# Second half of the tokens: first layers spread over the experts' slots, shared sum joined at expert 11, last expert in two banks, two stores

## The chip, the cores and the metric

The kernel runs on the 8 cores of one Trainium2 chip. Each core computes one batch entry of 512 tokens with 128 features; all weights are on every core, and the cores do not talk to each other. The metric is the device time in microseconds of the slowest core. The kernel before takes 133.93 us, the median of three runs (133.31, 133.93 and 134.25). All arrays are float32.

## The reference

One block of attention and one of experts, each with a layer norm before and after it and a residual sum:

```
x = x + layernorm(attention(layernorm(x), w_qkv, w_out))
x = x + layernorm(ffn(layernorm(x), ...))
```

The attention has 8 heads of 128 ("castle" attention: besides queries, keys and values there is a second set, `qu`, `ku`, `vu`, whose sigmoid scores above the diagonal form a term that is taken off the scores). The change touches only the second block:

```
shared = relu(xt @ sW1 + sb1) @ sW2 + sb2
probs  = softmax(xt @ router_W + router_b)          # 15 experts
cw     = probs where among the top 3 of the token, else 0
h      = relu(einsum('nd,edh->neh', xt, eW1) + eb1)
ye     = einsum('neh,ehd->ned', h, eW2) + eb2
ffn    = shared + einsum('ned,ne->nd', ye, cw)
```

Every expert is computed for every token, and its output is weighed with `cw`, which is 0 for 12 of 15 experts.

## The kernel before, in words

The 512 tokens are four tiles of 128, and `HALVES` cuts them into two halves of two tiles. Attention is worked in eight units of heads and tiles; the first half of the tokens is done three units before the last, so that its expert block is started inside the last unit. From about 104 us the program is the list `FFN_STEPS`, made by `ffn_steps()`: tuples of a stage, a half and an expert. Every engine walks the same list and does its own share of each step, in that order; semaphores alone join them. No scheduler moves anything.

For one half (256 tokens) and one expert two steps matter:

- `hidden`, the first layer: three TensorE matmuls of 128x256 in a split of high and low parts (lines 497 to 499) into one of three PSUM banks (`HID_BANK`), then bias and relu on ScalarE (line 989) into the buffer `hidden`, which shares its memory with `vu`.
- `expert`, the second layer: two matmuls of 128x128 in full float32, one for each tile (line 746; the profile counts each as two, so an expert has four), into one of three banks in turn (`YE_BANK`: banks 6, 7 and 0). A bank may be written again only after its last expert was taken out of it (`ye_added` or `ye_weighed`). Most experts are taken out by VectorE, which adds weight times output to `ffn` (line 1352, or 1344 for the first one of a half): its "own" experts. Those in the table `SHARED` are weighed by ScalarE instead (line 1001, into `weighed`) and added by GpSimd into `shared` (line 449), which started as the gated bias and the shared expert.

At the step `add_shared` VectorE joins the two sums (line 1365). `finish` then takes the layer norm of `ffn`: sums (1094), their combination (1102), variance (1105), the inverse root as a power on GpSimd (396), the subtraction of the mean (1375) while that runs, and for the second half the result on VectorE (1381). For the first half GpSimd makes the result (457, 461) behind the second half's expert 0 (`MAKE_RESULT`). SyncE stores each half when it is ready (359).

The second half's 16 first layers are one queue: the shared expert first, then experts 0 to 14. Seven go behind the first half's experts 8 to 14. The other nine, those of experts 6 to 14, go one ahead of each of the second half's experts 0 to 8; `slot` is used below for the place of one expert in this list. Experts 9 to 14 then come without a first layer beside them.

```
    for e in range(E):
        if hidden:
            steps.append(hidden.pop(0))
        steps.append(("expert", 1, e))
```

Of the kernel before, what the change touches and what calls it, by code (L numbers as in the profile page):

```python
# [37 lines left out]
HALVES = [(0, NT // 2), (NT // 2, NT)]  # L38
# [71 lines left out]


HID_LAG = 8
ADD_SHARED = 13
MAKE_RESULT = 0

SHARED = [(0, 1, 4, 7, 10), (1, 4, 7, 10)]


def ffn_steps():

    after_hidden = {6: [("top_gates", 0)], 7: [("att_tokens", 1)], 8: [("att_stats", 1)], 9: [("att_normalise", 1)],
                    10: [("x1_stats", 1)], 11: [("gates_turned", 0)], 13: [("gate_bias", 0)]}
    after_expert = {0: [("x1_normalise", 1)], 3: [("x1_turned", 1)], 7: [("logits", 1)],
                    9: [("exp_gates", 1), ("gates", 1)], 10: [("top_gates", 1)], 12: [("add_shared", 0)],
                    13: [("gates_turned", 1)], 14: [("gate_bias", 1)]}
    steps = [("att_moved", 1, 0)]
    for e in range(EARLY_HIDDEN, E):
        steps.append(("hidden", 0, e))
        steps += [(stage, n, 0) for stage, n in after_hidden.get(e, [])]

    hidden = [("hidden", 1, e) for e in [E, *range(E)]]
    for e in range(E):
        steps.append(("expert", 0, e))
        steps += [(stage, n, 0) for stage, n in after_expert.get(e, [])]
        if e >= HID_LAG:
            steps.append(hidden.pop(0))
    steps.append(("finish", 0, 0))
    for e in range(E):
        if hidden:
            steps.append(hidden.pop(0))  # L140
        steps.append(("expert", 1, e))
        if e == MAKE_RESULT:
            steps.append(("result", 0, 0))
        if e == ADD_SHARED:
            steps.append(("add_shared", 1, 0))
    return steps + [("finish", 1, 0)]


# [8 lines left out]
EXPERT_ORDER = [(n, e) for stage, n, e in FFN_STEPS if stage == "expert"]  # L157
SHARED_ORDER = [(n, e) for n, e in EXPERT_ORDER if e in SHARED[n]]
OWN_ORDER = [(n, e) for n, e in EXPERT_ORDER if e not in SHARED[n]]
HALF_TILES = NT // 2  # L160
# [3 lines left out]
def tile(t, to=None):  # L164
    return slice(t * P, (t + 1 if to is None else to) * P)


def castle_moe(nc, x, w_qkv, w_out, router_w, router_b, s_w1, s_b1, s_w2, s_b2, e_w1, e_b1, e_w2, e_b2, out):
    ALU, ACT, AX = mybir.AluOpType, mybir.ActivationFunctionType, mybir.AxisListType
    ctx = ExitStack()  # L170
    with ctx:
# [59 lines left out]
        w2 = sb("w2", [P, EA, D])  # L231
# [34 lines left out]
        VALUES_A = [0, 2, 4, 5, 6, 7, 15]  # L266
        HID_BANK = [b_la, *b_rows]
        YE_BANK = [*b_pt, b_att]
        b_tokens = [b_pt[1], b_q]
        b_tail = [b_u, b_q]  # L270

        def value_bank(k):
# [7 lines left out]
            row_made row_maxed row_exped inv_made row_normed pt_made pt_hi pt_moved att_made att_moved atok_made  # L280
            stats_made mv_made var_made rstd_made att_normed x1_ready x1n_ready yt_made yhi_made ylo_made y_joined
            logits_made logits_shifted gates_exped route_step cw_ready
            cwt_made cwt_moved bias_made bias_moved hid_made hid_ready ye_made ye_added ye_weighed shared_added shared_joined ffn_normed ffn_centred result_ready""".split()
        s = {n: ctx.enter_context(nc.semaphore(n)) for n in names + ["w_" + n for n in QKVS]}

        def p_blocks(dst, src, u, slots):
# [51 lines left out]
        @block.sync  # L338
        def _(sp):
            sp.dma_start(x_in[:, :, :], xv).then_inc(s["x_loaded"], 16)  # L340
            for n in order[0:2] + ["vu"] + order[2:]:
                sp.dma_start(w_raw[n], w_qkv[:, QKVS[n] * 1024:(QKVS[n] + 1) * 1024]).then_inc(s["w_" + n], 16)
            sp.dma_start(wo_raw[:, :, :], w_out.rearrange("(h p) n -> p h n", p=P)).then_inc(s["wo_loaded"], 16)
            sp.dma_start(w1_raw[:, 0:E, :], e_w1.rearrange("e d n -> d e n")).then_inc(s["ffn_loaded"], 16)
            sp.dma_start(w1_raw[:, E, :], s_w1).then_inc(s["ffn_loaded"], 16)
            sp.dma_start(w2[:, 0:E, :], e_w2.rearrange("e d n -> d e n")).then_inc(s["ffn_loaded"], 16)
            sp.dma_start(w2[:, E, :], s_w2).then_inc(s["ffn_loaded"], 16)

            sp.wait_ge(s["pads_made"], 2)
            sp.dma_start(b1_raw[0:E, :], e_b1).then_inc(s["ffn_loaded"], 16)  # L350
            sp.dma_start(b1_raw[E:EA, :], s_b1.rearrange("(a n) -> a n", a=1)).then_inc(s["ffn_loaded"], 16)
            sp.dma_start(b2[0:E, :], e_b2).then_inc(s["ffn_loaded"], 16)
            sp.dma_start(b2[E:EA, :], s_b2.rearrange("(a n) -> a n", a=1)).then_inc(s["ffn_loaded"], 16)
            sp.dma_start(rw[:, 0:E], router_w).then_inc(s["ffn_loaded"], 16)
            sp.dma_start(rb[:, :], router_b.partition_broadcast(P)).then_inc(s["rb_loaded"], 16)
            for n, (lo, hi) in enumerate(HALVES):

                sp.wait_ge(s["result_ready"], n + 1)
                sp.dma_start(ov[:, lo:hi, :], result[:, lo:hi, :]).then_inc(s["stored"], 16)

            sp.wait_ge(s["stored"], 16 * len(HALVES))


        @block.gpsimd
# [128 lines left out]
        def _(pe):  # L493
            mm = nc.tensor.matmul
# [239 lines left out]
            def output_layer(n, e):  # L734
                lo, hi = HALVES[n]
                k = EXPERT_ORDER.index((n, e))

                pe.wait_ge(s["hid_ready"], HIDDEN_ORDER.index((n, e)) + 1)
                if k >= len(YE_BANK):
                    before = EXPERT_ORDER[k - len(YE_BANK)]  # L740
                    if before in SHARED_ORDER:
                        pe.wait_ge(s["ye_weighed"], HALF_TILES * (SHARED_ORDER.index(before) + 1))
                    else:
                        pe.wait_ge(s["ye_added"], HALF_TILES * (OWN_ORDER.index(before) + 1))
                for t in range(hi - lo):
                    last = mm(YE_BANK[k % len(YE_BANK)][:, tile(t)], hidden[:, e, tile(t)], w2[:, e, :], start=True, stop=True)  # L746
                last.then_inc(s["ye_made"], 1)
# [120 lines left out]
        def _(act):  # L868
# [141 lines left out]
            def ffn_step(stage, n, e):  # L1010
                if stage == "att_moved":
                    att_moved(n)
                elif stage == "x1_turned":
                    y_high(n)
                elif stage == "exp_gates":
                    exp_gates(n)
                elif stage == "gates_turned":
                    move_gates(n)
                elif stage == "hidden":
                    relu(n, e)  # L1020
                elif stage == "gate_bias":
                    move_bias(n)
                elif stage == "expert" and e in SHARED[n]:
                    weigh_expert(n, e)
# [52 lines left out]

            for todo in LAST_UNIT_STEPS[-1] + FFN_STEPS:
                ffn_step(*todo)


        @block.vector
        def _(dve):
# [248 lines left out]
            def add_expert(n, e):  # L1332
                lo, hi = HALVES[n]
                k, ye = OWN_ORDER.index((n, e)), EXPERT_ORDER.index((n, e))
                first = k == 0 or OWN_ORDER[k - 1][0] != n
                if first:

                    dve.wait_ge(s["cw_ready"], n + 1)

                dve.wait_ge(s["ye_made"], ye + 1)  # L1340
                for t in range(lo, hi):
                    made, weight = YE_BANK[ye % len(YE_BANK)][:, tile(t - lo)], cw[:, t, e:e + 1]
                    if first:
                        last = v.tensor_scalar(ffn[:, t, :], made, weight, None, ALU.mult)
                    else:

                        if joined and joined[-1] == (n, done[0]):

                            dve.wait_ge(s["shared_joined"], t + 1)
                        else:  # L1350
                            wait_added(n, t)
                        last = v.scalar_tensor_tensor(ffn[:, t, :], made, weight, ffn[:, t, :], ALU.mult, ALU.add)  # L1352
                    last.then_inc(s["ye_added"], 1)
# [14 lines left out]
            def finish(n):  # L1368

                lo, hi = HALVES[n]  # L1370
                row_sums(ffn_tile, lo, hi, lambda t: wait_added(n, t))
                row_variances(lo, hi)
                if n:
                    for t in range(lo, hi):
                        last = v.tensor_scalar(normed[:, t, :], ffn[:, t, :], mv[:, t, 0:1], None, ALU.subtract)
                    last.then_inc(s["ffn_centred"], 1)

                    dve.wait_ge(s["ffn_centred"], 1)
                    dve.wait_ge(s["rstd_made"], norms[0])
                    for t in range(lo, hi):  # L1380
                        last = v.scalar_tensor_tensor(result[:, t, :], normed[:, t, :], rstd[:, t:t + 1], x1[:, t, :], ALU.mult, ALU.add)
                    last.then_inc(s["result_ready"], 1)


            joined, done = [], [0]
# [104 lines left out]
```

## Time and profile before

| | before |
|---|---|
| runs (us) | 134.25, 133.93, 133.31; median 133.93 |
| profiled execution (us) | 133.96 |
| its span, slowest core (core 1) | 132.2 |
| spans of the eight cores | 130.3 to 132.2 |
| busy: TensorE, VectorE, ScalarE, GpSimd | 92%, 70%, 67%, 39% |
| instructions | 2599 |

The span is the time from the first to the last instruction of a core; what the device time has beyond it lies before and after. Busy shares are averages over the whole span. A line number is a line of the kernel before. TensorE's matmuls are pipelined and their ends are modelled, so neighbouring matmuls overlap in the rows. In rows of a timeline the first number is the start, the second the time from the start of the first to the end of the last instruction of the row, `xN` their number, and the bracket gives the idle time ahead of the row and who ended it.

### The profile page before, as it was taken

How to read it: one execution, taken by the hardware profiler on the slowest of the kernel's cores; microseconds unless marked ns; L12 is line 12 of the kernel's file. 1: busy time of each engine (PE TensorE's matmuls, PEld its weight loads, DVE VectorE, ACT ScalarE, POOL GpSimd, SP SyncE). 2: the span in 40 equal slices, each digit the busy share in tenths (PEclk: the TensorE clock that was granted, in tenths of full speed). 3: DMA queues.
4: the chain of work that ended last, by engine and by line, in shares of the span. 5: the costliest groups of instructions: out<-in, count | busy, mean ns of one | idle time of the engine just before them, and what ended most of it. 6: DMA issues, size and time to landing. Idle time of an engine off the chain costs nothing.

```text
span 132.2 us, 2599 instructions; the slowest of 8 cores (130.3 to 132.2 us)
## 1 busy us (share of the span) xinstructions
PE 121.2 (92%) x897; PEld 115.0 (87%) x897; DVE 93.2 (70%) x308; ACT 88.5 (67%) x233; POOL 51.6 (39%) x85
## 2 busy tenths in 40 slices
PE   6629999999999999999999999999999999999920
PEld 6529979988898999999999989998999999999920
DVE  0423697608687889767788789899772698965591
ACT  3003846588867899879795895865968857577600
POOL 6300300340124556547555475516501273258320
PEclk9999999999999999999999999999999999999996
DMA  4799995800000000000000000000000000001001
GB/s 94 134 280 328 298 300 153 246 5 0 0 7 2 0 0 0 5 0 0 0 0 7 0 0 2 0 5 0 2 0 0 5 0 0 0 0 40 7 0 40
DMA packets 7501, 6.49 MB, mean 49 GB/s; under 512 B 544, under 2 KB 6720, under 8 KB 7488
## 3 DMA queue, kind: packets, MB, share of 16 engines
q1 hardware_dynamic: 7488, 6.32, 17.5%
q8 instruction: 7, 0.11, 0.4%
q14 instruction: 6, 0.05, 0.1%
HBM read 6.06 MB, written 0.26 MB: 48 GB/s over the span
## 4 chain that ended last, share of the span: by engine, by line
PE 81%; DMA 6%; DVE 4%; issue 3%; ACT 2%; POOLq 1%; POOL 1%; SPq 0%; DVEq 0%; ACTq 0%
PE bank L497 15%; PE bank L499 15%; PE bank L498 15%; PE bank L746 9%; PE bank L589 6%; DMA work<-in_w_qkv 6%; PE bank L558 5%; PE bank L775 3%; PE bank L792 3%; PE bank L605 2%; DVE wu_lo L1131 2%; PE bank L546 1%; PE bank L568 1%; DVE work L1186 1%; PE bank L714 1%
## 5 line engine op out<-in xcount | busy, mean ns | idle before, releaser
L411 POOL TENSOR_SCALAR work<-work,row_inv 128x512 f32<-128x512 f32 (+3 forms) x32 | 16.9, 533 | 16.8 <-DVE row_inv L1194 16.8
L915 ACT ACTIVATE work<-work,neg_max 128x512 f32<-128x512 f32 (+3 forms) x32 | 17.7, 556 | 8.3 <-DVE neg_max L1186 8.3
L746 PE MATMUL bank<-w,vu 128*128 128x128 f32 x120 | 16.9, 278 | 0.0
L989 ACT ACTIVATE vu<-bank,b 128x256 f32<-128x256 f32 x32 | 14.2, 475 | 4.0 <-PE bank L499 3.9
L1186 DVE CUSTOM_DVE_ANT_0 work<-bank,work 128x512 f32<-128x512 f32 (+3 forms) x32 | 14.9, 482 | 1.8 <-POOL work L402 1.5
L746 PEld LDWEIGHTS bank<-w,vu 128*128 128x128 f32 x120 | 15.2, 191 | 0.2
L1352 DVE SCALAR_TENSOR_TENSOR late<-bank,qu_t,late 128x128 f32<-128x128 f32 x38 | 10.9, 343 | 3.7 <-PE bank L746 3.6
L396 POOL TENSOR_TENSOR rstd<-var_eps,half_power 128x2 f32<-128x2 f32 (+1 forms) x7 | 5.3, 753 | 20.1 <-DVE var_eps L1105 20.0
L1131 DVE TENSOR_TENSOR p_lo<-bank,p_hi 128x384 fp32r<-128x384 f32 (+2 forms) x26 | 12.2, 491 | 1.1 <-ACT p_hi L927 1.0
L589 PE MATMUL bank<-ident,work 128*128 128x128 f32 x80 | 11.7, 275 | 0.0
L402 POOL TENSOR_SCALAR_AFFINE_SELECT work<-work 128x512 f32<-128x512 f32 x8 | 5.1, 637 | 16.4 <-DVE work L1177 16.4
L927 ACT ACTIVATE p_hi<-bank 128x384 fp32r<-128x384 f32 (+2 forms) x26 | 10.8, 455 | 0.5 <-PE bank L589 0.3
L497 PE MATMUL bank<-qu_hi,w_lo 128*128 128x256 f32 x32 | 10.9, 339 | 0.0
L1029 ACT ACTIVATE work<-bank 128x512 f32<-128x512 f32 x5 | 3.0, 601 | 10.3 <-PE bank L775 10.3
L589 PEld LDWEIGHTS bank<-ident,work 128*128 128x128 f32 x80 | 9.3, 142 | 0.5 <-DVE q_lo L1131 0.3
L497 PE MATMUL bank<-p_hi,vp_lo 128*128 128x256 f32 (+2 forms) x30 | 9.7, 322 | 0.0
L497 PE MATMUL bank<-xn_hi,q_lo 128*128 128x512 f32 (+2 forms) x24 | 9.4, 390 | 0.0
L498 PE MATMUL bank<-qu_lo,w_hi 128*128 128x256 f32 x32 | 9.0, 280 | 0.0
L1131 DVE TENSOR_TENSOR q_lo<-bank,q_hi 128x256 fp32r<-128x256 f32 (+2 forms) x8 | 4.4, 555 | 6.4 <-ACT q_hi L897 6.4
L499 PE MATMUL bank<-qu_hi,w_hi 128*128 128x256 f32 x32 | 8.9, 279 | 0.0
L499 PE MATMUL bank<-p_hi,vp_hi 128*128 128x256 f32 (+2 forms) x30 | 8.8, 293 | 0.0
L449 POOL TENSOR_TENSOR late<-late 128x256 f32<-128x256 f32 x9 | 6.6, 729 | 5.6 <-ACT late L1001 5.5
(165 smaller groups left out, 378.1 us busy)
## 6 DMA issues: line engine op xcount, KB each, us to landing
vu<-in_w_qkv SPq DMA_DIRECT2D x4, 512.0 KB, 11.1
work<-in_w_qkv SPq DMA_DIRECT2D x2, 512.0 KB, 8.7
late<-in_eW SPq DMA_DIRECT2D x1, 960.0 KB
w<-in_eW SPq DMA_DIRECT2D x1, 960.0 KB
late<-in_w_out SPq DMA_DIRECT2D x1, 512.0 KB, 14.7
x_in<-in_x SPq DMA_DIRECT2D x1, 256.0 KB, 3.2
out<-late SPq DMA_DIRECT2D x2, 128.0 KB, 1.8
late<-in_sW SPq DMA_DIRECT2D x1, 64.0 KB
```

Of the source, the lines that this page charges most:

```text
L411: g.tensor_scalar(probs(u, c), probs(u, c), row_inv[:, c:c + 1], 1.0, ALU.mult, ALU.mult).then_inc(s["row_normed"], 1)
L497: mm(dst, a_lo, c_hi, start=start, stop=False, skip_group_check=skip)
L498: mm(dst, a_hi, c_lo, start=False, stop=False, skip_group_check=skip)
L499: return mm(dst, a_hi, c_hi, start=False, stop=stop, skip_group_check=skip)
L589: last = nc.tensor.transpose(p_bank(u, g)[:, at:at + P], probs(u, c)[:, tile(j)], ident[:, :])
L746: last = mm(YE_BANK[k % len(YE_BANK)][:, tile(t)], hidden[:, e, tile(t)], w2[:, e, :], start=True, stop=True)
L915: a(probs(u, c), probs(u, c), ACT.Exp, bias=neg_max[:, c:c + 1], scale=-1.0, accum_out=row_sum[:, c:c + 1]).then_inc(s["row_exped"], 1)
L927: last = a(dst, src, ACT.Copy)
L989: a(hidden[:, e, 0:w], HID_BANK[k % len(HID_BANK)][:, 0:w], ACT.Relu, bias=b1[:, e:e + 1]).then_inc(s["hid_ready"], 1)
L1131: return v.tensor_tensor(dst, src, hi.bitcast(F32), ALU.subtract)
L1186: v.tensor_tensor_reduce(out=probs(u, c), in0=row_place(u, n), in1=neg_silu[u % 2][:, c, S - w:S], scale=-1.0, scalar=BIG, op0=ALU.add, op ...
L1352: last = v.scalar_tensor_tensor(ffn[:, t, :], made, weight, ffn[:, t, :], ALU.mult, ALU.add)
```

## The change

Four edits, all for the second half of the tokens (tiles 2 and 3):

1. `HID_SLOTS`: the nine first layers (experts 6 to 14) go ahead of the experts 1, 2, 3, 5, 6, 8, 9, 10 and 11 instead of ahead of 0 to 8.
2. `SHARED[1]` is (1, 4, 6, 8) instead of (1, 4, 7, 10): ScalarE and GpSimd take experts 6 and 8, VectorE takes 7 and 10. The shared sum is joined behind expert 11 (`ADD_SHARED`) instead of 13.
3. The last expert (14) is written into two other banks, one tile each (`LAST_BANK`: banks 2 and 1), with a semaphore for each tile (`last_ye`), and VectorE waits for each tile apart.
4. The result of each tile raises `tile_ready`. The first of the two tiles is stored by SyncE, the second by ScalarE's queue; before, SyncE stored both in one transfer of 128 KB.

```diff
-ADD_SHARED = 13
+ADD_SHARED = 11
 MAKE_RESULT = 0
-
-SHARED = [(0, 1, 4, 7, 10), (1, 4, 7, 10)]
+HID_SLOTS = [1, 2, 3, 5, 6, 8, 9, 10, 11]
+
+SHARED = [(0, 1, 4, 7, 10), (1, 4, 6, 8)]
...
     for e in range(E):
-        if hidden:
+        if e in HID_SLOTS:
             steps.append(hidden.pop(0))
         steps.append(("expert", 1, e))
...
+        LAST_BANK = [b_u, b_q]
...
-            for n, (lo, hi) in enumerate(HALVES):
-
-                sp.wait_ge(s["result_ready"], n + 1)
-                sp.dma_start(ov[:, lo:hi, :], result[:, lo:hi, :]).then_inc(s["stored"], 16)
-
-            sp.wait_ge(s["stored"], 16 * len(HALVES))
+            lo, hi = HALVES[0]
+
+            sp.wait_ge(s["result_ready"], 1)
+            sp.dma_start(ov[:, lo:hi, :], result[:, lo:hi, :]).then_inc(s["stored"], 16)
+            t = HALVES[1][0]
+
+            sp.wait_ge(s["tile_ready"], 1)
+            sp.dma_start(ov[:, t, :], result[:, t, :]).then_inc(s["stored"], 16)
+
+            sp.wait_ge(s["stored"], 16 * 3)
...
+                if (n, e) == EXPERT_ORDER[-1]:
+
+                    pe.wait_ge(s["bias_moved"], len(HALVES))
+                    for t, b in enumerate(LAST_BANK):
+                        mm(b[:, tile(t)], hidden[:, e, tile(t)], w2[:, e, :], start=True, stop=True).then_inc(s["last_ye"], 1)
+                    return
...
+            t = HALVES[1][1] - 1
+
+            act.wait_ge(s["tile_ready"], HALF_TILES)
+            act.dma_start(ov[:, t, :], result[:, t, :]).then_inc(s["stored"], 16)
...
-                dve.wait_ge(s["ye_made"], ye + 1)
+                final = (n, e) == EXPERT_ORDER[-1]
+                if not final:
+
+                    dve.wait_ge(s["ye_made"], ye + 1)
                 for t in range(lo, hi):
-                    made, weight = YE_BANK[ye % len(YE_BANK)][:, tile(t - lo)], cw[:, t, e:e + 1]
+                    if final:
+
+                        dve.wait_ge(s["last_ye"], t - lo + 1)
+                    bank_of = LAST_BANK[t - lo] if final else YE_BANK[ye % len(YE_BANK)]
+                    made, weight = bank_of[:, tile(t - lo)], cw[:, t, e:e + 1]
...
                     for t in range(lo, hi):
-                        last = v.scalar_tensor_tensor(result[:, t, :], normed[:, t, :], rstd[:, t:t + 1], x1[:, t, :], ALU.mult, ALU.add)
-                    last.then_inc(s["result_ready"], 1)
+                        v.scalar_tensor_tensor(result[:, t, :], normed[:, t, :], rstd[:, t:t + 1], x1[:, t, :], ALU.mult, ALU.add)\
+                            .then_inc(s["tile_ready"], 1)
```

TensorE, end of the program, before: from expert 7 of the second half (bank 7) over the last first layer to expert 11 (bank 0); behind it stand only experts 12, 13 and 14, in banks 6, 7 and 0.

```order
L746 MATMUL bank7<-w2,vu 128x128 x2
L497 MATMUL bank4<-qu_hi,w1_lo 128x256
L498 MATMUL bank4<-qu_lo,w1_hi 128x256
L499 MATMUL bank4<-qu_hi,w1_hi 128x256
L746 MATMUL bank0<-w2,vu 128x128 x2
L746 MATMUL bank6<-w2,vu 128x128 x2
L746 MATMUL bank7<-w2,vu 128x128 x2
```

The same in the changed kernel, from expert 10 (bank 7) to the end:

```order
L759 MATMUL bank7<-w2,vu 128x128 x2
L504 MATMUL bank4<-qu_hi,w1_lo 128x256
L505 MATMUL bank4<-qu_lo,w1_hi 128x256
L506 MATMUL bank4<-qu_hi,w1_hi 128x256
L759 MATMUL bank0<-w2,vu 128x128 x2
L759 MATMUL bank6<-w2,vu 128x128 x2
L759 MATMUL bank7<-w2,vu 128x128 x2
L756 MATMUL bank2<-w2,vu 128x128
L756 MATMUL bank1<-w2,vu 128x128
```

The first layer of expert 14 now stands ahead of expert 11 instead of ahead of expert 8, and expert 14 no longer uses the bank of expert 11.

VectorE, before: experts 11 (bank 0), 12 (bank 6) and 13 (bank 7), the join (`late<-late`), expert 14 (bank 0), and the first operation of the layer norm.

```order
L1352 SCALAR_TENSOR_TENSOR late<-bank0,qu_t,late 128x128 [waits ye_added,ye_made]
L1352 SCALAR_TENSOR_TENSOR late<-bank0,qu_t,late 128x128 [waits ye_added]
L1352 SCALAR_TENSOR_TENSOR late<-bank6,qu_t,late 128x128 [waits ye_added,ye_made]
L1352 SCALAR_TENSOR_TENSOR late<-bank6,qu_t,late 128x128 [waits ye_added]
L1352 SCALAR_TENSOR_TENSOR late<-bank7,qu_t,late 128x128 [waits ye_added,ye_made]
L1352 SCALAR_TENSOR_TENSOR late<-bank7,qu_t,late 128x128 [waits ye_added]
L1365 TENSOR_TENSOR late<-late 128x128 [waits ye_added,shared_added]
L1365 TENSOR_TENSOR late<-late 128x128 [waits ye_added]
L1352 SCALAR_TENSOR_TENSOR late<-bank0,qu_t,late 128x128 [waits shared_joined,ye_made]
L1352 SCALAR_TENSOR_TENSOR late<-bank0,qu_t,late 128x128 [waits shared_joined]
L1094 BN_STATS stats<-late 128x6 [waits ye_added] x2
```

The same experts in the changed kernel, with expert 14 in banks 2 and 1:

```order
L1376 SCALAR_TENSOR_TENSOR late<-bank0,qu_t,late 128x128 [waits ye_added,ye_made]
L1376 SCALAR_TENSOR_TENSOR late<-bank0,qu_t,late 128x128 [waits ye_added]
L1389 TENSOR_TENSOR late<-late 128x128 [waits ye_added,shared_added]
L1389 TENSOR_TENSOR late<-late 128x128 [waits ye_added]
L1376 SCALAR_TENSOR_TENSOR late<-bank6,qu_t,late 128x128 [waits shared_joined,ye_made]
L1376 SCALAR_TENSOR_TENSOR late<-bank6,qu_t,late 128x128 [waits shared_joined]
L1376 SCALAR_TENSOR_TENSOR late<-bank7,qu_t,late 128x128 [waits ye_added,ye_made]
L1376 SCALAR_TENSOR_TENSOR late<-bank7,qu_t,late 128x128 [waits ye_added]
L1376 SCALAR_TENSOR_TENSOR late<-bank2,qu_t,late 128x128 [waits ye_added,last_ye]
L1376 SCALAR_TENSOR_TENSOR late<-bank1,qu_t,late 128x128 [waits ye_added,last_ye]
L1111 BN_STATS stats<-late 128x6 [waits ye_added] x2
```

The number of operations from expert 11 to the layer norm is the same; the join moved from the fourth place to the second, and each tile of expert 14 has a wait of its own.

## Rows read from the trace of the kernel before

**Rows 1.** The view of the cores: span, mean granted TensorE clock.

```profile
core 1: 132.2 us, clock 0.991
...
die 0 (median of its cores): 131.8 us, clock 0.974
die 1 (median of its cores): 130.9 us, clock 0.976
```

**Rows 2.** The page: busy tenths in 40 equal slices of the span.

```profile
PE   6629999999999999999999999999999999999920
```

**Rows 3.** The chain of waits, 120 to 134 us: start, us, what.

```profile
123.12 1.35 PE bank L746 x12
...
124.50 0.37 ACT late L1001
...
125.26 0.73 POOL late L449
125.99 2.52 issue
```

**Rows 4.** The timeline of VectorE, second half's experts to the end.

```profile
118.81 0.61 DVE L1352 SCALAR_TENSOR_TENSOR late<-bank,qu_t,late 128x128 f32<-128x128 f32 x2 [0.92 <-PE bank L746]
...
123.61 1.13 DVE L1352 SCALAR_TENSOR_TENSOR late<-bank,qu_t,late 128x128 f32<-128x128 f32 x4 [0.99 <-PE bank L746]
125.08 1.64 DVE L1352 SCALAR_TENSOR_TENSOR late<-bank,qu_t,late 128x128 f32<-128x128 f32 x6 [0.35 <-PE bank L746]
126.65 0.48 DVE L1365 TENSOR_TENSOR late<-late 128x128 f32<-128x128 f32 x2
127.05 0.60 DVE L1352 SCALAR_TENSOR_TENSOR late<-bank,qu_t,late 128x128 f32<-128x128 f32 x2
127.57 0.47 DVE L1094 BATCH_NORM_STATS2 stats<-late 128x6 f32<-128x128 f32 x2
...
128.37 0.47 DVE L1375 TENSOR_SCALAR late<-late,mv 128x128 f32<-128x128 f32 x2
129.36 0.61 DVE L1381 SCALAR_TENSOR_TENSOR late<-late,rstd 128x128 f32<-128x128 f32 x2 [0.52 <-POOL rstd L396]
```

**Rows 5.** The timeline of TensorE around experts 0, 2 and 8.

```profile
116.21 0.28 PE L497 MATMUL bank<-qu_hi,w_lo 128*128 128x256 f32 x1
...
116.56 0.61 PE L746 MATMUL bank<-w,vu 128*128 128x128 f32 x4
...
117.36 0.61 PE L746 MATMUL bank<-w,vu 128*128 128x128 f32 x4
...
118.17 0.60 PE L746 MATMUL bank<-w,vu 128*128 128x128 f32 x4
...
122.96 3.56 PE L746 MATMUL bank<-w,vu 128*128 128x128 f32 x28
```

**Rows 6.** Timelines: TensorE at expert 11, ScalarE at expert 10, GpSimd.

```profile
124.36 0.68 PE L746 MATMUL bank<-w,vu 128*128 128x128 f32 x4
124.55 0.68 PE L746 MATMUL bank<-w,vu 128*128 128x128 f32 x4
...
124.50 0.63 ACT L1001 ACTIVATE late<-bank,qu_t 128x128 f32<-128x128 f32 x2 [0.70 <-PE bank L746]
...
121.19 0.73 POOL L449 TENSOR_TENSOR late<-late 128x256 f32<-128x256 f32 x1 [0.17 <-ACT late L1001]
```

**Rows 7.** SyncE's issue; a window over the store (last: GB/s); transfers: KB, us.

```profile
130.00 0.40 SPq L359 DMA_DIRECT2D out<-late  x1
...
130.90:131.45 0.55, 0.00 (x0) 0.00 (x0) 0.00 (x0) 0.00 (x0) 0.00 (x0) 0.50 0.79 231
...
x_in<-in_x SPq DMA_DIRECT2D x1, 256.0 KB, 3.2
out<-late SPq DMA_DIRECT2D x2, 128.0 KB, 1.8
...
rb<-in_router_b SPq DMA_DIRECT2D x1, 7.5 KB, 2.6
```

More of the change, by code:

```diff
@@ L145, in ffn_steps @@
             steps.append(("add_shared", 1, 0))
+    assert not hidden
     return steps + [("finish", 1, 0)]
@@ L282, in castle_moe @@
             logits_made logits_shifted gates_exped route_step cw_ready
-            cwt_made cwt_moved bias_made bias_moved hid_made hid_ready ye_made ye_added ye_weighed shared_added shared_joined ffn_normed ffn_centred result_ready""".split()
+            cwt_made cwt_moved bias_made bias_moved hid_made hid_ready ye_made ye_added ye_weighed shared_added shared_joined ffn_normed ffn_centred result_ready tile_ready last_ye""".split()
         s = {n: ctx.enter_context(nc.semaphore(n)) for n in names + ["w_" + n for n in QKVS]}
```

## The prediction

> **What bounds the kernel now.** I read the cores first: all eight lie within 1.9 us (130.3 to 132.2), core 1 ends last, neither die is held back in clock [rows 1]. The busy shares and the 40 slices come next: TensorE is above 90% busy until two slices from the end, and then it is empty [rows 2]. So the kernel is bound by TensorE almost to the end and by something else in the last 6 us. The order of the last waits tells by what. The chain view names ScalarE's weighing of expert 10, GpSimd's adding of it, and then 2.52 us of "issue" [rows 3]. That piece must be read against VectorE's own rows. VectorE runs without a gap from 125.08 to 128.84, so the late shared sum (ready at 125.99) held nobody: VectorE came to it at 126.65 [rows 3, 4]. The end is: expert 11's matmuls, a queue of VectorE work, one power on GpSimd, two result operations, one store.
>
> **Where TensorE stands when that queue begins.** In the second half each expert with a first layer beside it takes 0.80 us (116.56 to 117.36), an expert alone about 0.45 (12 matmuls in 1.35 us, four for an expert) and a first layer after another one 0.35 (116.21 to 116.56) [rows 3, 5]. TensorE therefore starts expert 8 at 122.96, and without a wait would start expert 11 three times 0.445 later, at 124.30. Its matmuls end 0.61 after their start and VectorE follows 0.04 after that (118.17 + 0.60 to 118.81), which gives 124.95 [rows 4, 5]. VectorE really starts expert 11 at 125.08 [rows 4]. The 0.13 between is a bank wait: expert 11 takes the bank of expert 8, which VectorE adds only from 123.61 and frees at 124.21, and TensorE's matmul at 124.36 stands where 124.30 was due, with 0.19 to the next one instead of 0.11 [rows 4, 6].
>
> **Part 1, the first layers spread.** The work of TensorE is the same: 9 first layers and 15 experts. Slots 0, 4 and 7 lose theirs, slots 9, 10 and 11 gain one. New starts: expert 0 at 116.21 (its first layer in front is gone), then 0.80 for each slot with a first layer and 0.445 for each without. That puts expert 3 at 118.61, expert 5 at 119.86, expert 8 at 121.90, expert 9 at 122.70, expert 10 at 123.50, and expert 11 at 116.21 + 9 × 0.80 + 2 × 0.445 = 124.30: exactly the unstalled start of before. Up to there the experts are earlier by 0.35 to 1.06, and each of them was followed by slack, so that buys nothing by itself. What it buys is the bank: expert 8's bank is freed by ScalarE at about 121.90 + 0.61 + 0.63 = 123.14 instead of 124.21, over 1 us before expert 11 needs it. The 0.13 goes. **Gain 0.13.** The lower bound is 0 (VectorE's start may have another cause), the upper one 0.13, since expert 11 has the same 11 experts and 9 first layers ahead of it.
>
> **Part 2, the shared set (1, 4, 6, 8), joined at expert 11.** VectorE still adds 11 experts. Expert 9 and 10 come at 123.35 and 124.15 and take 0.52 each (six operations 0.26 apart in 1.64 us [rows 4]), so it is free at 124.67 and idle until 124.95. Then comes what came before, in another order: expert 11 (0.52), the join (126.65 to 127.05, 0.40), experts 12, 13 and 14 (1.56), together 2.48 [rows 4]. The row sums start at 124.95 + 2.48 = 127.43 against 127.57. The join is moved ahead of two experts but still lies behind expert 11, inside the queue, so its 0.40 is saved by nobody; that is why this part costs and gives nothing. Its new wait is for GpSimd. Expert 8 is weighed until 123.14 and added 0.12 later in 0.73 us (rows of expert 10: 124.50 + 0.63, then 125.26 + 0.73 [rows 3, 6]), done at 124.0, and needed at 125.47. The slack is 1.4 us. GpSimd before that is held by the first half's result and then by the adds of experts 1 and 4 until 121.92 [rows 6], and expert 6, weighed at about 121.9, is done at 122.8. ScalarE loses the weighing of expert 10 behind the last first layer. A first layer's result is read an expert's slot or more later; the tightest is expert 14's, made by 124.3, passed by ScalarE in 0.48, used at 125.6.
>
> **Part 3, expert 14 in two banks.** TensorE reaches expert 14 at 125.64 and ends its first tile near 126.1, its second at 126.25. VectorE comes to it at 124.95 + 0.52 + 0.40 + 1.04 = 126.91. Both are 0.7 us early, so neither the free banks nor the wait by tile moves the end: **0**. Two semaphores in front of an operation are nothing new; those of before had two in front of each expert's first tile, at the same 0.26 spacing [rows 4].
>
> **Part 4, two stores.** From the end of the last result operation (129.97) the store is issued at 130.00, takes 0.40 on SyncE's queue, moves its bytes from about 130.9 to 131.45 and lands 1.8 after the issue, at 131.8 [rows 7]. Now tile 2 goes out when its own operation ends, 0.26 earlier, with 64 KB from SyncE, and tile 3 from ScalarE's queue with 64 KB at 130.00. I take the end as set by the second one. Its start is unchanged; it has half of the bytes. In the 0.55 us window over the transfer 231 GB/s are moved, 127 KB of its 131; it begins a little inside that window, so I take 0.5 us for the whole and 0.25 for half, and the first tile's bytes, 0.26 us ahead, are just out of the way. **Gain 0.25**, as long as ScalarE issues as SyncE does. No row shows a store on ScalarE's queue. The bounds: a gain of 0.5 if only the fixed part were left, and a loss of 1.4 if the first transfer of a queue costs what the first one on SyncE's did (the input's, 3.2 us from issue to landing, against 1.8 [rows 7]). I take the value next to the stores' own rows, since they have the same direction, shape of row and time in the kernel.
>
> The Trainium skill's page "DMA: Bandwidth & Descriptors", section "Issuing engines are not separate DMA queues", speaks against this part: issuing from several engines saves only the sequencer's time to initiate. Here that would be at most the 0.40 us row of the issue, and nothing in bytes; my sum does not use it.
>
> **Sum.** 0.13 + 0 + 0 + 0.25 = 0.38 less. The profiled execution took 133.96 us for a span of 132.2, and 0.38 off is 133.58. It stands 0.03 above the median of 133.93, so the forecast is **133.55 us**, 0.3% less. About 1% (1.34 us) is what a measurement of this kernel tells from no change, so this counts as the same.
>
> **Rivals.**
> (a) *The stores do not shorten, and the bank wait stays.* If issue to landing is a fixed 1.8 whatever the bytes, the last store issued at 130.00 lands where it did. In favour: both 128 KB stores need 1.8 to 1.9, and a load of only 7.5 KB needed 2.6 [rows 7]. Against: the bytes are visibly 0.5 us of it. With the bank's 0.13 also lost: 133.9. The Trainium skill's page "DMA: Bandwidth & Descriptors", section "Anatomy of one DMA — SWDGE (gpsimd) path", puts most of a transfer at a constant 2.0 us and the rest at bytes over 436 GB/s; by that the half store saves an estimated 0.15 us, and the time would be 133.65.
> (b) *Slower: the first transfer on ScalarE's queue.* The end waits for all three stores. If the store on a queue not used so far lands after 3.2 us, as the input did, it lands at 133.2 instead of 131.8. With Part 1 kept: +1.4 - 0.13 = +1.3, giving 135.2. It decides from the point where ScalarE's store takes over 1.93 us (1.80 + 0.13). For it: no row shows that queue at all. Against: the input is read, is twice as large and lies at the start of the program, when nothing had run yet [rows 7].
> (c) *Faster by more: VectorE's queue dissolves.* If the earlier experts let the last ones be added as they come, the sums would start just behind expert 14's second tile: 126.25 + 0.04 + 0.34 = 126.6 instead of 127.57, and with the store's 0.25 the time would be 132.7. Against: no expert from 11 on comes earlier, 2.48 us of VectorE work stand behind expert 11, and TensorE needs only 1.3 for the same stretch.
> (d) *The join waits.* If GpSimd were 1.4 us later than worked out, VectorE would wait in the middle of its queue. Each further 1 us would give 1 us. Nothing in [rows 6] makes it that late.
>
> **How the numbers follow.** Forecast 0.66, (a) 0.21, (b) 0.06, (c) 0.05, (d) 0.02. The unknown costs reach from 0.63 less (0.13 and 0.5) to nothing saved, which is 133.3 to 133.95. The three runs before spread from 133.31 to 134.25, so a median of three may lie 0.25 off; that gives 133.05 to 134.2, which takes in (a), and leaves (b), (d) and most of (c) out. Faster by over 1% (below 132.6) needs (c) and a little more: 0.04. Slower by over 1% (above 135.27) needs (b) at its bound or (d): 0.04. Within 1%: 0.92.
>
> **What the profile after would show.** TensorE: expert 0 before its neighbour's first layer, no matmul of expert 11 with 0.19 to the next. VectorE: expert 11 at about 124.95, no gap from there to the sums at 127.43, the join in its second place; row by row I allow 0.1 and compare on a core with the same length up to 116. GpSimd: last shared add done near 124.0. Stores: two issues 0.26 apart, the ScalarE one landing 1.55 after its issue. A gap ahead of the join proves (d) and the end of ScalarE's store later than 1.93 us proves (b). The prediction is wrong if VectorE is idle anywhere behind expert 11, or if the second landing comes 1.8 or more after its issue.

## The result, and the profile after

The changed kernel takes 133.77 us, the median of 20 runs; the kernel before took 134.09 us over 20 runs beside it. The ratio is 0.9972 with a 95% interval of 0.9962 to 0.9983: 0.28% or 0.37 us faster, which by the bound of 1% is "the same". The prediction was 0.38 us less. In some executions, two of these 20 among them, a pair of cores showed a lower granted clock (0.81 to 0.84) and the time was some 14 us longer; the ratios leave such executions out, which is in part why 0.37 is not the 0.32 between the two medians, and in such a profile only the other cores are read.

The page and the cores of the changed kernel, to be held against [rows 1, 2]. What is new in the page is queue q10, which carries ScalarE's store.

```profile
span 132.0 us, 2601 instructions; the slowest of 8 cores (129.8 to 132.0 us)
...
q1 hardware_dynamic: 7360, 6.26, 17.5%
...
q10 hardware_dynamic: 144, 0.07, 0.2%
...
core 3: 132.0 us, clock 0.969
```

Cores reach the expert block at different times, up to 2 us apart, so spans cannot show a tenth. The end of the program can: in every kernel below the cores agree within 0.02 us on how far VectorE's row sums start behind one anchor, the start of expert 5's first layer in the second half (115.77 in the kernel before, 115.91 here). All distances below are from that anchor; "tail" is from the start of the two result operations to the end of the span, where the span is given to 0.1 us, so it is a mean over the cores.

TensorE of the changed kernel, core 3 (start, us, what), against [rows 5, 6]:

```profile
115.91 0.37 PE L504 MATMUL bank<-qu_hi,w_lo 128*128 128x256 f32 x1
...
116.36 0.60 PE L759 MATMUL bank<-w,vu 128*128 128x128 f32 x4
...
124.45 1.50 PE L759 MATMUL bank<-w,vu 128*128 128x128 f32 x12
125.81 0.68 PE L756 MATMUL bank<-w,vu 128*128 128x128 f32 x4
```

Expert 0 stands directly behind expert 5's first layer (0.45 after the anchor, 0.79 before). Expert 11 starts at 124.45, distance 8.54: 124.30 - 115.77 = 8.53 was forecast, 124.36 (8.59) was the row before, followed by a step of 0.19. The 12 matmuls of experts 11 to 13 take 1.50; they run without a stop.

VectorE of the same core, against [rows 4]:

```profile
123.50 0.61 DVE L1376 SCALAR_TENSOR_TENSOR late<-bank,qu_t,late 128x128 f32<-128x128 f32 x2 [0.99 <-PE bank L759]
124.29 0.61 DVE L1376 SCALAR_TENSOR_TENSOR late<-bank,qu_t,late 128x128 f32<-128x128 f32 x2 [0.19 <-PE bank L759]
125.10 0.61 DVE L1376 SCALAR_TENSOR_TENSOR late<-bank,qu_t,late 128x128 f32<-128x128 f32 x2 [0.19 <-PE bank L759]
125.62 0.48 DVE L1389 TENSOR_TENSOR late<-late 128x128 f32<-128x128 f32 x2
126.02 1.64 DVE L1376 SCALAR_TENSOR_TENSOR late<-bank,qu_t,late 128x128 f32<-128x128 f32 x6
127.58 0.48 DVE L1111 BATCH_NORM_STATS2 stats<-late 128x6 f32<-128x128 f32 x2
...
129.37 0.61 DVE L1405 SCALAR_TENSOR_TENSOR late<-late,rstd 128x128 f32<-128x128 f32 x2 [0.52 <-POOL rstd L403]
```

The rows are experts 9, 10 and 11, the join, experts 12 to 14, the sums. VectorE waits for TensorE three times (0.99, 0.19, 0.19), last ahead of expert 11 at 9.19 (before 9.31), and then never again: 2.48 us later the sums start, at 11.67 (before 11.80). On the eight cores it is 11.65 to 11.67 against 11.79 to 11.80. The join ran inside the queue at 9.71. That is 0.13 to 0.14 of the gain.

GpSimd's last add and the two stores (SPq and ACTq are the issues; then the transfers with KB and us to landing; then windows over them, last column GB/s), against [rows 6, 7]:

```profile
123.45 0.73 POOL L456 TENSOR_TENSOR late<-late 128x256 f32<-128x256 f32 x1 [0.49 <-ACT late L1014]
...
129.75 0.34 SPq L366 DMA_DIRECT2D out<-late  x1
...
130.02 0.37 ACTq L1096 DMA_DIRECT2D out<-late  x1
...
out<-late SPq DMA_DIRECT2D x1, 64.0 KB, 1.6
out<-late ACTq DMA_DIRECT2D x1, 64.0 KB, 1.6
...
130.60:130.80 0.20, 0.00 (x0) 0.00 (x0) 0.00 (x0) 0.00 (x0) 0.00 (x0) 0.53 0.82 241
...
131.00:131.20 0.20, 0.00 (x0) 0.00 (x0) 0.00 (x0) 0.00 (x0) 0.00 (x0) 0.50 0.68 195
131.20:131.40 0.20, 0.00 (x0) 0.00 (x0) 0.00 (x0) 0.00 (x0) 0.00 (x0) 0.50 0.08 21
```

The shared sum is ready at 124.18, distance 8.27, 1.4 us ahead of its join. The stores are issued 0.27 apart, each lands 1.6 after its issue where one of 128 KB needed 1.8. The tail is 2.63 us on average (2.58 to 2.70), against 2.87 (2.83 to 2.92): 0.24 less. Most of the width of these two ranges is the rounding of the span. 0.13 and 0.24 add up to the measured 0.37, whose interval reaches from 0.23 to 0.51.

### The profile page after: what moved, and what is told of

It is laid out like the page before. It is cut to its first block, busy times and chain, and to the rows that moved or that the text cites. A ratio compares the mean times of both kernels' runs of the same rounds, so it can differ in the third digit from the quotient of the medians.

```text
span 132.0 us, 2601 instructions; the slowest of 8 cores (129.8 to 132.0 us)
## 1 busy us (share of the span) xinstructions
PE 120.8 (92%) x897; PEld 114.9 (87%) x897; DVE 93.2 (71%) x308; ACT 88.9 (67%) x233; POOL 51.7 (39%) x85
## 4 chain that ended last, share of the span: by engine, by line
PE 82%; DMA 6%; issue 4%; DVE 3%; ACT 1%; POOLq 1%; POOL 1%; SPq 0%; DVEq 0%
PE bank L504 15%; PE bank L506 15%; PE bank L505 15%; PE bank L759 8%; PE bank L596 6%; DMA work<-in_w_qkv 6%; PE bank L565 5%; PE bank L788 5%; PE bank L805 4%; PE bank L612 2%; PE bank L553 1%; PE bank L575 1%; DVE work L1203 1%; PE bank L721 1%; DVE xn L1132 1%
## 5 line engine op out<-in xcount | busy, mean ns | idle before, releaser
L759 PE MATMUL bank<-w,vu 128*128 128x128 f32 x116 | 16.4, 276 | 0.0
L759 PEld LDWEIGHTS bank<-w,vu 128*128 128x128 f32 x116 | 14.7, 191 | 0.2
L505 PE MATMUL bank<-p_lo,vp_hi 128*128 128x256 f32 (+2 forms) x30 | 8.7, 291 | 0.0
```

Source lines behind the costliest of these rows:

```text
L505: mm(dst, a_hi, c_lo, start=False, stop=False, skip_group_check=skip)
```

## The experiments

Distances in us from the anchor, means over the cores; numbers in brackets are the second half's shared experts.

| kernel | VectorE's expert 11 | row sums | TensorE ends | tail |
|---|---|---|---|---|
| before | 9.31 | 11.80 | 10.75 | 2.87 |
| changed | 9.18 | 11.66 | 10.57 | 2.63 |
| only the layers spread | 9.17 | 11.66 | 10.61 | 2.98 |
| only the shared set and join | 9.32 | 11.80 | 10.76 | 2.88 |
| only expert 14's banks | 9.31 | 11.78 | 10.69 | 2.91 |
| only the stores | 9.31 | 11.79 | 10.75 | 2.67 |
| own bank for expert 11 | 9.18 | 11.79 | 10.69 | 2.90 |
| own banks for 11 and 12 | 9.18 | 11.66 | 10.63 | 2.90 |
| changed, both stores on SyncE | 9.17 | 11.66 | 10.57 | 2.80 |
| changed, join at 9 | 9.23 | 11.30 | 10.62 | 2.67 |
| changed, (1, 4, 6), join at 8 | 9.17 | 11.25 | 10.56 | 2.65 |
| the same, layers ahead of 11 and 13 | 8.8 | 11.20 | 10.86 | 2.64 |
| the same, layers ahead of 11 and 12 | 8.8 | 11.18 | 10.48 | 2.66 |

The tails fall into groups by their stores alone: one store of 128 KB 2.87 to 2.98 (six kernels), one 64 KB store on each of two queues 2.63 to 2.67 (six kernels), both on one queue 2.80. The 2.98 is the widest single profile (2.86 to 3.13 by core): its store is that of the kernel before, and it landed after 1.8 to 2.1 us, on four of the eight cores after 1.9 or more. So a landing can be 0.2 us late in one execution without a change of kernel.

The four single edits and the own bank for expert 11 have no ratio of times; they are read in the trace alone. The others have a ratio to the kernel before.

### Each edit alone

The layers alone, on the kernel before:

```diff
+HID_SLOTS = [1, 2, 3, 5, 6, 8, 9, 10, 11]
...
-        if hidden:
+        if e in HID_SLOTS:
```

> Only the first layers are spread; shared set (1, 4, 7, 10), join at 13, banks and store as before. Measured in the trace from the start of expert 5's first layer (115.77 in the kernel before) to VectorE's expert 11 (9.31 before) and to the row sums (11.80 before). My theory: the bank of expert 8 is now freed 1 us early, so 9.18 and 11.67, and the store unchanged: 0.13 us less in all, 0.1%, at the edge of what is measurable. Rival 'the join's move made room in the queue': no change here, 9.31 and 11.80. Rival 'spreading alone delays the shared sum': expert 10 is weighed late and the join waits, the sums after 11.80.

VectorE of this kernel, core 2 (anchor 115.99):

```profile
125.16 1.64 DVE L1353 SCALAR_TENSOR_TENSOR late<-bank,qu_t,late 128x128 f32<-128x128 f32 x6 [0.99 <-PE bank L747]
126.72 0.48 DVE L1366 TENSOR_TENSOR late<-late 128x128 f32<-128x128 f32 x2
```

Experts 11, 12 and 13 from 9.17, the join at its old place, the sums at 11.65 to 11.67 on all cores. The whole gain ahead of the store is here.

The shared set and the join alone:

```diff
-ADD_SHARED = 13
+ADD_SHARED = 11
...
-SHARED = [(0, 1, 4, 7, 10), (1, 4, 7, 10)]
+SHARED = [(0, 1, 4, 7, 10), (1, 4, 6, 8)]
```

> Only the shared set (1, 4, 6, 8) and the join at expert 11; first layers, banks and store as before. My theory: nothing is won, and expert 8 now leaves its bank only when ScalarE, behind the last relu, has weighed it, about 0.2 later than VectorE did before, so expert 11 starts later: 9.4 to 9.5 to VectorE's expert 11 and 11.9 to 12.0 to the sums; the device time the same or up to 0.15 us longer. Rival 'the join's move is what pays': the sums at 11.67 and 0.13 us less.

VectorE, then ScalarE's weighing of expert 8, core 1 (anchor 116.18):

```profile
124.45 1.65 DVE L1352 SCALAR_TENSOR_TENSOR late<-bank,qu_t,late 128x128 f32<-128x128 f32 x6 [0.64 <-PE bank L746]
126.02 0.48 DVE L1365 TENSOR_TENSOR late<-late 128x128 f32<-128x128 f32 x2
126.42 1.64 DVE L1352 SCALAR_TENSOR_TENSOR late<-bank,qu_t,late 128x128 f32<-128x128 f32 x6
...
124.00 0.63 ACT L1001 ACTIVATE late<-bank,qu_t 128x128 f32<-128x128 f32 x2
```

Nothing is won, as expected; but nothing is lost either, where 0.1 to 0.2 was expected. ScalarE frees expert 8's bank at 8.45, the same moment at which VectorE did (8.44), and VectorE is itself busy with experts 9 and 10 (from 8.27) until expert 11's turn at 9.31. The join is paid in full wherever it stands in an unbroken queue.

The two banks alone (with one store behind both result tiles):

```diff
+        LAST_BANK = [b_u, b_q]
...
+                if (n, e) == EXPERT_ORDER[-1]:
...
+                    for t, b in enumerate(LAST_BANK):
+                        mm(b[:, tile(t)], hidden[:, e, tile(t)], w2[:, e, :], start=True, stop=True).then_inc(s["last_ye"], 1)
```

> Only expert 14 in two banks (and a semaphore for each result tile, with one store that waits for both). My theory: TensorE ends 0.1 to 0.2 us earlier, VectorE does not notice: 9.31 and 11.80 as before, time unchanged within 0.1%. Rival 'the last expert is what the tail waits for': the sums before 11.7.

TensorE ends at 10.69 instead of 10.75, where 0.1 to 0.2 was expected, and VectorE's sums move from 11.80 to 11.77 to 11.79, at most 0.03. TensorE gains little because the branch for expert 14 stands behind the wait for expert 11's bank, which is still there. VectorE comes to expert 14 at about 11.27 and finds it done for half a microsecond.

The stores alone:

```diff
-                sp.dma_start(ov[:, lo:hi, :], result[:, lo:hi, :]).then_inc(s["stored"], 16)
+            sp.dma_start(ov[:, t, :], result[:, t, :]).then_inc(s["stored"], 16)
...
+            act.dma_start(ov[:, t, :], result[:, t, :]).then_inc(s["stored"], 16)
```

> Only the two stores, the first tile from SyncE, the second from ScalarE's queue. My theory: the sums at 11.80 as before, the last landing 1.55 to 1.6 us after its issue instead of 1.8, 0.2 to 0.25 us less, 0.17%. Rival 'a fixed time whatever the bytes': landing at 1.8, no change. Rival 'ScalarE's queue is slower to start': over 1.8.

The sums at 11.78 to 11.80, both stores 1.6 to landing, the tail 2.67 (2.62 to 2.71): 0.20 less than before. A first transfer on ScalarE's queue costs nothing extra at the end of the program.

### Is it really the bank?

In the kernel before the bank of expert 8 is free at 124.21 and expert 11's matmul was due at 124.30, so by these two rows alone there would be no wait. But each matmul has a weight load ahead of it. These are the last load of expert 10 and the first of expert 11, core 1 of the kernel before:

```profile
124.08 0.19 PEld L746 LDWEIGHTS bank<-w,vu 128*128 128x128 f32 x1
124.33 0.19 PEld L746 LDWEIGHTS bank<-w,vu 128*128 128x128 f32 x1
```

Loads follow each other after 0.11 where nothing is waited for, so the second was due at 124.19, before the bank was free; it started 0.12 after the bank was free and 0.14 late, and that is the delay of VectorE's expert 11. In the changed kernel there is no such step ahead of expert 11.

One edit on the kernel before gives expert 11 a bank that nothing else uses by then, without moving a layer:

```diff
+        def ye_bank(n, e, k):
+            return b_u if (n, e) == (1, 11) else YE_BANK[k % len(YE_BANK)]
...
+                if (n, e) == (1, 11):
+                    pe.wait_ge(s["bias_moved"], len(HALVES))
-                if k >= len(YE_BANK):
+                elif k >= len(YE_BANK):
```

> The kernel before with one edit: expert 11 goes into bank 2, which nothing else uses by then, and so waits for no bank; order, join and store as before. It takes the bank wait away without moving a first layer. My theory: VectorE's expert 11 at 9.18 instead of 9.31 us behind the start of expert 5's first layer, the row sums at 11.66 instead of 11.80, as with the first layers spread. Rival 'VectorE's start is late for another cause, and spreading helped by its order': 9.31 and 11.80.

TensorE's expert 12 and VectorE from expert 11, core 3 (anchor 116.00):

```profile
125.11 0.68 PE L751 MATMUL bank<-w,vu 128*128 128x128 f32 x4
...
125.18 1.78 DVE L1357 SCALAR_TENSOR_TENSOR late<-bank,qu_t,late 128x128 f32<-128x128 f32 x6 [0.21 <-PE bank L751]
126.88 0.48 DVE L1370 TENSOR_TENSOR late<-late 128x128 f32<-128x128 f32 x2
127.28 0.60 DVE L1357 SCALAR_TENSOR_TENSOR late<-bank,qu_t,late 128x128 f32<-128x128 f32 x2
127.80 0.47 DVE L1099 BATCH_NORM_STATS2 stats<-late 128x6 f32<-128x128 f32 x2
```

Half a miss. Expert 11 came at 9.18, as expected, so its lateness was the bank; but the sums stayed at 11.79. The six operations that take 1.64 elsewhere take 1.78: the missing 0.14 is now ahead of expert 12, whose matmul starts at 9.11 where 8.99 was free, because its bank 6 is held by expert 9 (free at about 8.98, the weight load due at 8.87). So a second kernel gave both experts a bank of their own:

```diff
-            return b_u if (n, e) == (1, 11) else YE_BANK[k % len(YE_BANK)]
+            return {(1, 11): b_u, (1, 12): b_q}.get((n, e), YE_BANK[k % len(YE_BANK)])
```

> The kernel before with experts 11 and 12 in banks 2 and 1 of their own, nothing else. With a bank for expert 11 alone the same 0.13 came back one expert later: TensorE's expert 12 stood for bank 6 until VectorE had added expert 9. My theory, mended: both waits are one debt, because VectorE falls behind from expert 8 on and frees two banks late; with both banks free expert 11 starts on VectorE at 9.18, expert 12 at 9.70 behind it without a gap, and the sums at 11.66, as in the changed kernel. Rival 'the wait moves on to expert 13, whose bank ScalarE frees late too': a gap ahead of expert 13 and the sums at 11.80.

VectorE, core 6:

```profile
125.13 1.65 DVE L1357 SCALAR_TENSOR_TENSOR late<-bank,qu_t,late 128x128 f32<-128x128 f32 x6 [0.21 <-PE bank L751]
126.70 0.49 DVE L1370 TENSOR_TENSOR late<-late 128x128 f32<-128x128 f32 x2
```

The hole is gone, the sums start at 11.66, and the time is 0.9987 of before (0.9976 to 0.9997), 0.17 us, in the size of the 0.14 in the trace. Two bank waits in a row are what spreading the layers removed.

### What the store's gain consists of

```diff
-            act.wait_ge(s["tile_ready"], HALF_TILES)
-            act.dma_start(ov[:, t, :], result[:, t, :]).then_inc(s["stored"], 16)
...
+                sp.wait_ge(s["tile_ready"], t - HALVES[1][0] + 1)
+                sp.dma_start(ov[:, t, :], result[:, t, :]).then_inc(s["stored"], 16)
```

> The changed kernel with both tile stores from SyncE, none on ScalarE's queue. By the issues seen (0.34 each, the first 0.38 behind the start of the last result operations) the second is free at 0.75 where ScalarE issued at 0.64. My theory: the landing comes 1.6 after its issue, so the end is about 0.1 us later than in the changed kernel and still 0.1 earlier than with one store: 2.73 from the start of the result operations to the end of the span, where before had 2.87 and the changed kernel 2.63. Rival 'it is the second queue that pays, the bytes do not count': 2.87 or more.

The two issues on SyncE, core 4:

```profile
129.97 0.82 SPq L366 DMA_DIRECT2D out<-late  x2
```

The pair occupies SyncE's queue for 0.82, so the second is issued 0.12 later than ScalarE's was, and it lands 1.63 to 1.66 after its issue where ScalarE's landed after 1.59 to 1.62; the tail is 2.80 (2.77 to 2.85). Of the 0.24 that the stores give in the changed kernel, about 0.17 therefore hangs on the second queue, 0.12 of it by the later issue, and about 0.07 remains without it; that is less than the 0.2 by which a landing was late in one profile, so it stands on this one profile. The time is 0.9983 of before (0.9962 to 1.0004), which does not exclude no change. The rival "2.87 or more" falls, and the expected 2.73 was 0.07 too early.

### Where the next 0.4 us was

The changed kernel's VectorE has 0.99 us of idle time ahead of expert 9, and its join stands behind it. Two places were tried for the join, first with one number changed:

```diff
-ADD_SHARED = 11
+ADD_SHARED = 9
```

> The changed kernel with one number changed: the join behind expert 9 instead of 11, the shared set still (1, 4, 6, 8). GpSimd's add of expert 8 ends at 8.27 us behind the start of expert 5's first layer, VectorE is through with expert 9 at 8.11. My theory: the join waits 0.2 for GpSimd (8.3 to 8.7), then experts 10 (8.7), 11 (9.25), 12, 13 and 14 follow without a gap and the sums start at 11.3: 0.33 less than the changed kernel. So the join is hidden as soon as it stands ahead of the last idle time, and what is left of it is GpSimd's lateness. Rival 'the join costs its 0.40 wherever it stands': 11.66.

VectorE and GpSimd's last add, core 0 (anchor 116.18):

```profile
123.76 0.61 DVE L1376 SCALAR_TENSOR_TENSOR late<-bank,qu_t,late 128x128 f32<-128x128 f32 x2 [0.99 <-PE bank L759]
124.48 0.49 DVE L1389 TENSOR_TENSOR late<-late 128x128 f32<-128x128 f32 x2
124.89 2.67 DVE L1376 SCALAR_TENSOR_TENSOR late<-bank,qu_t,late 128x128 f32<-128x128 f32 x10
...
123.72 0.73 POOL L456 TENSOR_TENSOR late<-late 128x256 f32<-128x256 f32 x1 [0.48 <-ACT late L1014]
```

GpSimd ends at 124.45 and the join starts at 124.48, 0.2 behind the end of expert 9's turn. Then VectorE is busy to the end, with the sums at 11.30. The time is 0.9950 of before (0.9933 to 0.9967). Then with one shared expert less, so that the sum is ready earlier:

```diff
-ADD_SHARED = 11
+ADD_SHARED = 8
...
-SHARED = [(0, 1, 4, 7, 10), (1, 4, 6, 8)]
+SHARED = [(0, 1, 4, 7, 10), (1, 4, 6)]
```

> The changed kernel with the shared set (1, 4, 6) and the join behind expert 8; VectorE adds 12 experts instead of 11. In the changed kernel VectorE is idle for 0.99 us ahead of expert 9 and the shared sum of three experts is ready at 7.06 us behind the start of expert 5's first layer. My theory: the join (0.40) and expert 8 (0.52) fit in that gap, at 7.30 and 6.78, expert 11 still starts at 9.18, and 2.08 us instead of 2.48 stand behind it: the sums at 11.26, the device time 0.40 us less than the changed kernel, about 0.6% less than before. Rival 'the queue is as long as the work that VectorE has': the added expert costs 0.52, the sums at 11.66 or later. Rival 'TensorE's end decides': the sums not before its end plus 0.4, about 11.0.

VectorE, core 2 (anchor 116.21):

```profile
122.99 0.61 DVE L1376 SCALAR_TENSOR_TENSOR late<-bank,qu_t,late 128x128 f32<-128x128 f32 x2 [0.19 <-PE bank L759]
123.51 0.49 DVE L1389 TENSOR_TENSOR late<-late 128x128 f32<-128x128 f32 x2
123.91 1.29 DVE L1376 SCALAR_TENSOR_TENSOR late<-bank,qu_t,late 128x128 f32<-128x128 f32 x4
125.39 2.16 DVE L1376 SCALAR_TENSOR_TENSOR late<-bank,qu_t,late 128x128 f32<-128x128 f32 x8 [0.19 <-PE bank L759]
127.46 0.47 DVE L1111 BATCH_NORM_STATS2 stats<-late 128x6 f32<-128x128 f32 x2
```

VectorE does an expert more than in the changed kernel (12 instead of 11) and is through 0.41 us sooner: expert 8 and the join filled the gap, expert 11 comes at 9.18 as ever, and four experts without a join follow. The time is 0.9957 of before (0.9940 to 0.9974).

Last, the first layers of experts 13 and 14 were moved back, so that experts 10 to 12 come earlier:

```diff
-HID_SLOTS = [1, 2, 3, 5, 6, 8, 9, 10, 11]
+HID_SLOTS = [1, 2, 3, 5, 6, 8, 9, 11, 13]
```

> The kernel with the join in the gap, and the first layers of experts 13 and 14 one and two slots later (ahead of 11 and 13). Experts 10, 11 and 12 then come 0.35 us earlier, 13 and 14 as before. My theory, step by step in us behind the start of expert 5's first layer: expert 10 at 8.22 (behind expert 9), expert 11 at 8.83, expert 12 at 9.35, expert 13 at 10.08, expert 14 at 10.60, the sums at 11.12; 0.14 less than with the join in the gap alone, 0.54 less than the changed kernel. Rival 'expert 14's first layer now comes too late': TensorE waits for its relu, expert 14 after 10.7, and the gain is gone.

TensorE's experts 13 and 14, and ScalarE's relu of expert 14, core 3 (anchor 116.36):

```profile
125.78 0.61 PE L759 MATMUL bank<-w,vu 128*128 128x128 f32 x4
126.51 0.71 PE L756 MATMUL bank<-w,vu 128*128 128x128 f32 x4
...
125.98 0.47 ACT L1002 ACTIVATE vu<-bank,b 128x256 f32<-128x256 f32 x1 [0.78 <-PE bank L506]
```

The relu ends at 126.45 and expert 14 starts at 126.51, 10.15 instead of 9.88, so the sums come at 11.20 where 11.12 was expected: the rival took 0.08 of the 0.14. The time is 0.9950 of before (0.9931 to 0.9970). With `[1, 2, 3, 5, 6, 8, 9, 11, 12]`:

> The kernel with the join in the gap, the first layers of experts 13 and 14 ahead of experts 11 and 12 (one slot earlier for the last than in the run before). There TensorE's expert 14 waited for its relu and started at 10.15 instead of 9.88. My theory: the relu now ends at 9.75, expert 14 starts at 9.88 and TensorE ends at 10.57 again, but expert 12 comes 0.35 later; VectorE: expert 12 at 9.63, 13 at 10.15, 14 at 10.67, the sums at 11.19, where the join in the gap alone has 11.25. Rival 'the late relu was not what held expert 14': TensorE ends at 10.86 again.

```profile
125.97 0.61 PE L756 MATMUL bank<-w,vu 128*128 128x128 f32 x4
...
125.73 1.64 DVE L1376 SCALAR_TENSOR_TENSOR late<-bank,qu_t,late 128x128 f32<-128x128 f32 x6 [0.19 <-PE bank L759]
127.29 0.48 DVE L1111 BATCH_NORM_STATS2 stats<-late 128x6 f32<-128x128 f32 x2
```

These are TensorE's expert 14 and VectorE's experts 12 to 14 on core 4 (anchor 116.10). Expert 14 is in time again, the sums start at 11.17 to 11.19, the time is 0.9931 of before (0.9907 to 0.9955), from two runs. TensorE ended at 10.48, not at the expected 10.57: VectorE adds expert 11 from 8.82 here, so its bank no longer holds up expert 14. The intervals of the four kernels with the join ahead of expert 11 overlap; that the last is the best of them is shown by the trace alone, by 0.02, 0.07 and 0.12 us. All beat the kernel before, and by their distances the changed one by 0.36 to 0.48 us; only for the last of them do the intervals say so too (the changed kernel's reaches down to 0.9962).

## Why the prediction held, point by point

- *The end is expert 11 and a queue of VectorE work.* Shown: in the changed kernel and with the layers alone the sums start 2.48 us after its turn, and taking 0.40 of work out of that queue took 0.41 off the start of the sums.
- *Part 1, 0.13.* Measured 0.13 to 0.14, and by the layers alone. The reason given was incomplete: it named expert 8's bank only. The bank of expert 9 made a second wait behind it, which alone would have kept all of the 0.13, as the own bank for expert 11 showed. Nor did it say why a bank free at 124.21 delays a matmul due at 124.30: the weight load ahead of it, due at 124.19, waits for the bank, and the prediction took its 0.13 from VectorE's start, so the size was not touched. That the number came out all the same is luck in part: spreading the layers frees both. The step missed by one expert: with VectorE busy from 123.61 to 124.73 every bank it still held was late, not only the first.
- *Part 2, 0, with 1.4 us of slack for GpSimd.* Measured 0 alone, the shared sum at 8.27 (forecast 124.0, 8.23). The claim that the join is paid by nobody's idle time behind expert 11 held, and what the prediction did not ask was where it would be free.
- *The relu of expert 14.* The prediction put the end of its first layer at 124.3; on the shared scale ScalarE was through at 125.13, 9.22, where 124.3 + 0.48 gives 9.01. The term left out that the last matmul of a first layer ends 0.28 after its start while the next one starts after 0.12. Harmless here with 0.7 us to spare; the same slip made the forecast for the layers ahead of 11 and 13 too good.
- *Part 3, 0.* Within 0.03. TensorE ended at 10.57, forecast 126.25 or 10.48; the wait for expert 11's bank was not seen to be still in the path, and did not matter.
- *Part 4, 0.25.* Measured 0.24 in the changed kernel and 0.20 alone, with a landing of 1.6 against the forecast 1.55. The bytes were taken as the reason and the queue as neutral. Both seem needed: with both stores on SyncE a landing is 0.2 shorter than with one of 128 KB, but the second issue comes later, and about 0.07 is left. The sentence of the Trainium skill's page "DMA: Bandwidth & Descriptors", section "Issuing engines are not separate DMA queues", that several issuers save only the sequencer's time, fits for 0.12 us of the 0.24, the later issue, which is below the 0.40 of a whole issue. It is no reason against the edit, since at the very end of a kernel this time is exposed.
- *Rivals.* (a) fell with the landings of 1.6 and the sums at 11.66; its estimate of 0.15 for half the bytes is below what the landings give, 1.6 against 1.8. (b) fell: ScalarE's first transfer landed in 1.6. (c) did not happen in the changed kernel; its mechanism, VectorE's queue dissolving, is what moving the join into the gap brought about in part. (d) did not happen, but GpSimd did hold the join for 0.2 us when it stood behind expert 9.
- *The number.* 133.55 was worked from the median of three runs shown, 133.93; over 20 runs the kernel before has 134.09. The difference of 0.38 came out at 0.37, closer than the interval of 0.23 to 0.51 can tell, so the last hundredths are luck; the absolute time was 0.22 too low, inside the range.

## What to carry to other kernels

Work that must be done once and depends on little (a join, a bias) belongs in the last idle time of the engine that does it, not in the queue behind the last wait: there 0.40 us of it cost its full 0.40. When a wait is removed, ask at once which wait stands behind it with the same cause; here a second bank was late by the same debt, and freeing one of two was worth nothing. A last store split by tile, with the second half on another engine's queue, saves the exposed issue and the bytes, some 0.2 us.

## What the runs showed of the hardware

A 64 KB store issued at the end lands 1.5 to 1.7 us after its issue, on SyncE's and ScalarE's queues alike, though ScalarE's had carried nothing before; a 128 KB one, seen on SyncE's only, lands after 1.8 to 1.9, and in one profile 2.1. Two stores issued one after the other from SyncE hold its queue for 0.82 us. A bank that came free 0.09 us before the matmul that needed it, but 0.02 us after that matmul's weight load was due, put TensorE's queue back by 0.14 us. The distance to the row sums repeats within 0.02 us over eight cores and between kernels that should have the same, while whole runs differ by over 0.5 us: a tenth of a microsecond can be read in the trace long before it can be timed.
